# Expert slots from running counts made while routing, and mixer weights split while routing

### What does this kernel compute?

```python
x = x + 0.5 * moe(layernorm(x))
x = x + mixer(layernorm(x))
x = x + 0.5 * moe(layernorm(x))

def moe(h):                                   # T = 8192 tokens, 64 experts, top 8, capacity 128
    topk_p, topk_i = top_k(softmax(h @ gate_w.T), 8)
    topk_p = topk_p / sum(topk_p)
    pos = cumsum(onehot(topk_i)) - 1          # place of a token in its expert's queue, in token order
    # only the first 128 tokens of each expert are kept
    y = einsum(silu(dispatch @ w_gate) * (dispatch @ w_up), w_down)    # inner size 384
    return sum of y[expert, pos] * topk_p over the experts of a token with pos < 128

def mixer(h):                                 # inner size 1024
    xs, z = split(h @ W_in.T)
    xc = silu(causal_conv4(xs) + conv_b)
    a = softplus((xc @ W_x[:32].T) @ W_dt.T + b_dt)
    return (xc * a * silu(z)) @ W_out.T
```

### What does the change do?

The product in the routing now multiplies the choices of a tile of 128 tokens with two triangles of ones: for each expert it gives, per token, how many tokens of the tile up to it chose the expert, and how many after it did. ScalarE copies both to bf16 and SP stores them to a table in memory, one per tile, with two made-up tiles of constants around the real ones. The slot search loads the table (66 tiles on partitions), takes each tile's total, adds the totals of earlier tiles by a product, compares with the slot numbers, and finds tile and place of each slot by small products and comparisons, four experts at a time. The mixer's input weights are loaded and split during the routing, one piece of 512 columns per step, and no longer during the first slot search. A barrier is added behind the first routing.

```diff
+    counts1, counts2 = (nc.dram_tensor(f"counts{n}", [1 + T // P + PAIRS, 2, E, P], BF16, kind="Internal").ap()
+                        for n in (1, 2))
...
             with WeightRing(nc, moe_w, KD * IN, KI * D, "a") as ring:
-                find_slots(nc, T, L, E, ident, windows, slot_token, ring, mixer_w, "a")
+                find_slots(nc, T, E, marks, counts1, slot_token, ring, "a")
                 experts(nc, x_rows, tab1, x1, ring, T, E, D, KD, IN, KI, ident, slot_token, "a")
-            mixer(nc, x1, x2, out_rows, tab2, group, NG, KD, MC, R, PAST, E, D, L, mixer_w, w_out,
-                  conv_w, conv_b, b_dt, ident, win_bits, minus_half, gate_sb, windows)
+            mixer(nc, x1, x2, out_rows, tab2, counts2, group, count_rows, NG, KD, MC, R, PAST, E, D, L, T, mixer_w,
+                  w_out, conv_w, conv_b, b_dt, ident, marks, minus_half, gate_sb)
         with WeightRing(nc, moe_w, KD * IN, KI * D, "b") as ring:
-            find_slots(nc, T, L, E, ident, windows, slot_token, ring, None, "b")
+            find_slots(nc, T, E, marks, counts2, slot_token, ring, "b")
             experts(nc, x2, tab2, out_rows, ring, T, E, D, KD, IN, KI, ident, slot_token, "b")
...
+            def store_counts(i, b):
+                sp.wait_ge(counts_read[b], i + 1)
+                sp.dma_start(count_rows(counts1, b, i), cnt[b][:, :].rearrange("q (j t) -> q j t", j=GT))\
+                  .then_inc(counts_out[b], 16)
...
+                    mixer_w.load(sp, i * 2 + b, b)
+                if not known(i) or i < NG - 1:
+                    for b in range(2):
+                        sp.wait_ge(xn_made, (i * 2 + b + 1) * GT)
+                        sp.wait_ge(x1_out[b], i * 16 + 16)
+                        sp.dma_start(X[b][:, :, :], group(x_rows, b, i + 1)).then_inc(x_in[b], 16)
+                if not known(i) or i > 0:
+                    for b in range(2):
+                        store_counts(i - 1, b)
             run_passes(sp, NG, one_pass)
...
+            sp.wait_ge(rest_made, 1)
+            tiles = counts1.shape[0] - PAIRS
+            sp.dma_start(counts1[tiles:].rearrange("a h e t -> (h e) a t"),
+                         rest[:, :].rearrange("q (a t) -> q a t", a=PAIRS)).then_inc(rest_out, 16)
...
-                    dve.wait_ge(chosen_turned, s - 1)
-                    h = slice(64 * b, 64 * b + 64)
-                    dve.tensor_copy(windows[h, bass.ds((i - 1) * (GW // WIN), GW // WIN)],
-                                    chosen_ps[b][h, 0:GW // WIN])
             each(dve, body)
+            dve.wait_ge(counts_read[1], NG)
+            count_rest(dve, marks, cnt[1], rest).then_inc(rest_made, 1)
...
+                def keep_counts():
+                    act.wait_ge(chosen_turned, s - 1)
+                    wait(act, counts_out[b], (i - 1) * 16)
+                    act.activation(cnt[b][:, :], chosen_ps[b][:, :], ACT.Copy).then_inc(counts_read[b], 1)
                 if over(s):
+                    keep_counts()
                     return
...
+                if not early(s):
+                    keep_counts()
+                mixer_w.make_hi(act, s, i, b)
             each(act, body)
...
-                    turn_mask(pe, chosen_ps[b], rt[b], win_bits, b).then_inc(chosen_turned, 1)
+                    wait(pe, counts_read[b], i - 1)
+                    count_mask(pe, chosen_ps[b], rt[b], marks).then_inc(chosen_turned, 1)
                 if over(s):
...
+                if not over(s):
+                    mixer_w.make_lo(pool, s, b)
             each(pool, body)
             for b in range(2):
                 pool.wait_ge(table_out[b], 16 * NG)
+    nc.clear_and_free_semaphores(sems)
+    nc.all_engine_barrier()
...
-def turn_mask(pe, bank, router, win_bits, b):
-    n = P // WIN
+def count_mask(pe, bank, router, marks):
+    E = P // 2
     for j in range(GT):
-        mm = pe.matmul(bank[64 * b:64 * b + 64, j * n:(j + 1) * n], router.chosen[:, j, :],
-                       win_bits[:, :], start=True, stop=True)
+        for h, marked in enumerate((marks.up_to, marks.after)):
+            mm = pe.matmul(bank[h * E:(h + 1) * E, j * P:(j + 1) * P], router.chosen[:, j, :],
+                           marked, start=True, stop=True)
     return mm
+def count_rest(dve, marks, cnt, rest):
+    return dve.tensor_tensor(rest[:, :].rearrange("q (a t) -> q a t", a=PAIRS),
+                             marks.whole[:, :].rearrange("q (a t) -> q a t", a=1)
+                             .broadcast_to([P, PAIRS, P]),
+                             cnt[:, 0:PAIRS * P].rearrange("q (a t) -> q a t", a=PAIRS), ALU.subtract)
...
+    def load(self, sp, s, b):
+        wait(sp, self.lo_made, s - 1)
+        sp.dma_start(self.stage[b][:, :], self.chunk(self.w_in, s)).then_inc(self.landed[b], 16)
+    def make_hi(self, act, s, i, b):
+        act.wait_ge(self.landed[b], i * 16 + 16)
+        act.activation(self.chunk(self.in_hi, s), self.stage[b][:, :], ACT.Copy).then_inc(self.hi_made, 1)
...
+    def make_lo(self, pool, s, b):
+        pool.wait_ge(self.hi_made, s + 1)
+        pool.tensor_tensor(self.chunk(self.in_lo, s), self.stage[b][:, :], self.chunk(self.in_hi, s),
+                           ALU.subtract).then_inc(self.lo_made, 1)
...
+def find_slots(nc, T, E, marks, counts, slot_token, ring, tag):
...
+    TILES = T // P + PAIRS
+    QUAD = 4
+    PART = 16
...
-            def take(keys, best, n):
-                for r in range(n // TOP_K):
-                    eight = best[:, r * TOP_K:(r + 1) * TOP_K]
-                    rest = keys[:, r * TOP_K:]
-                    dve.max(eight, rest)
-                    dve.drain()
-                    dve.match_replace(rest, eight, rest, 0.0)
-                    dve.drain()
...
-            take(win_keys[:, :], best_win[:, :], CAP)
...
-            take(keys[:, :, :].rearrange("p c t -> p (c t)"), best[:, :], CAP)
...
-            take(both[:, :], final[:, :], CAP)
...
+            for n, landed in enumerate(counts_in):
+                of = slice(n * PART, (n + 1) * PART)
+                for h in range(2):
+                    rows = counts[1 - h:1 - h + TILES, h, of]
+                    sp.dma_start(cnt[0:TILES, h, of, :], rows).then_inc(landed, 16)
+            for n, landed in enumerate(counts_in):
+                of = slice(n * PART, (n + 1) * PART)
+                dve.wait_ge(landed, 32)
+                dve.tensor_copy(total[0:TILES, of], cnt[0:TILES, 0, of, P - 1]).then_inc(total_made, 1)
+            def begin(q):
+                for e in range(q * QUAD, (q + 1) * QUAD):
+                    last = dve.tensor_scalar(begun[0:TILES, e, :], marks.index[0:TILES, :],
+                                             before[0:TILES, e:e + 1], None, ALU.is_ge)
+                last.then_inc(begun_made, 1)
+            dve.wait_ge(before_done, 1)
+            dve.tensor_copy(before[0:TILES, :], before_ps[0:TILES, 0:E])
+            for q in range(2):
+                begin(q)
+            for q in range(E // QUAD):
+                if q + 2 < E // QUAD:
+                    begin(q + 2)
+                dve.wait_ge(number_done, q + 1)
+                wait(dve, slot_done, q - 1)
+                dve.tensor_tensor(within[q % 2][:, :, :],
+                                  number_ps[q % 3][:, :].rearrange("t (e s) -> t e s", e=QUAD),
+                                  marks.index[:, :].rearrange("t (e s) -> t e s", e=1)
+                                  .broadcast_to([P, QUAD, P]), ALU.is_le).then_inc(within_made, 1)
+            dve.wait_ge(slot_done, E // QUAD)
+            dve.tensor_scalar(virtual[:, :], slot_ps[:, 0:E], float(T + P), float(-GW), ALU.is_ge, ALU.mult)
+            dve.scalar_tensor_tensor(out=slot_token[:, :], in0=slot_ps[:, 0:E], scalar=float(-P),
+                                     in1=virtual[:, :], op0=ALU.add, op1=ALU.add)
+            pe.wait_ge(total_made, E // PART)
+            pe.matmul(before_ps[0:TILES, 0:E], marks.earlier[0:TILES, 0:TILES], total[0:TILES, :],
+                      start=True, stop=True).then_inc(before_done, 1)
+            def add_slots(q):
+                pe.wait_ge(within_made, q + 1)
+                for n in range(QUAD):
+                    e = q * QUAD + n
+                    pe.matmul(slot_ps[:, e:e + 1], begun[0:TILES, e, :], marks.tile[0:TILES, :],
+                              start=True, stop=False)
+                    mm = pe.matmul(slot_ps[:, e:e + 1], within[q % 2][:, n, :], marks.ones[:, :],
+                                   start=False, stop=True)
+                mm.then_inc(slot_done, 1)
+            for q in range(E // QUAD):
+                pe.wait_ge(begun_made, q + 1)
+                wait(pe, within_made, q - 2)
+                for n in range(QUAD):
+                    e = q * QUAD + n
+                    at = slice(n * P, (n + 1) * P)
+                    pe.matmul(number_ps[q % 3][:, at], cnt[0:TILES, 0, e, :], begun[0:TILES, e, :],
```

(197 more changed lines are left out.)

91 lines of the change are left out of this document (34 added, 57 removed).

### What did one profiled run look like?

The page is one execution under the profiler, slowest core; times in us unless marked ns, Lnnn a source line. Parts: engine busy times, 40 slices in busy tenths (PEclk is TensorE's granted clock), DMA queues, the critical chain, the costliest instruction groups (busy, mean ns, idle before and its releaser), DMA issues. The chain is left out here.

```text
span 3077.6 us, 34983 instructions
## 1 busy us (share of the span) xinstructions
PE 2647.0 (86%) x10754; PEld 1876.6 (61%) x10754; DVE 1699.5 (55%) x3194; ACT 1025.7 (33%) x1882; POOL 1329.6 (43%) x1499
## 2 busy tenths in 40 slices
PE   8822999999949999999999989999998059999997
PEld 7821555555537777777777777777776035555554
DVE  6876222222147777797777787777885841222221
ACT  4520111111134454454454544544553011111111
POOL 1131454445424554444554444544543034444553
PEclk9656999999979999999999999999998579999999
DMA  6642999999820111110111100111100349999996
GB/s 216 209 174 100 336 336 333 330 328 336 254 62 1 42 44 43 41 43 2 43 43 43 41 29 15 43 43 41 43 30 32 125 144 325 326 332 314 341 337 187
DMA packets 125505, 469.67 MB, mean 153 GB/s; under 512 B 14704, under 2 KB 14960, under 8 KB 124656
## 3 DMA queue, kind: packets, MB, share of 16 engines
q1 hardware_dynamic: 82416, 359.45, 32.2%
q0 software_dynamic: 43008, 109.34, 13.6%
HBM read 380.53 MB, written 88.21 MB: 152 GB/s over the span
## 5 line engine op out<-in xcount | busy, mean ns | idle before, releaser
L1345 PE MATMUL c_chunk<-c_xt_hi,w_in_hi 128*128 128x512 f32 x1024 | 417.2, 407 | 1.4 <-DVE c_xt_lo L1048 1.4
L1346 PE MATMUL c_chunk<-c_xt_lo,w_in_hi 128*128 128x512 f32 x1024 | 410.6, 401 | 0.0
L1347 PE MATMUL c_chunk<-c_xt_hi,w_in_lo 128*128 128x512 f32 x1024 | 409.8, 400 | 0.0
L1066 DVE SCALAR_TENSOR_TENSOR c_temp<-c_xs,c_taps,c_temp 128x512 f32<-128x512 f32 x384 | 372.6, 972 | 30.4 <-ACT c_temp L1232 8.2
L1295 POOL TENSOR_TENSOR c_half_lo<-c_gated,c_half_hi 128x512 fp32r<-128x512 f32 x128 | 199.4, 1557 | 267.8 <-ACT c_half_hi L1202 267.8
L1329 POOL TENSOR_TENSOR c_half_lo<-c_gated,c_half_hi 128x512 fp32r<-128x512 f32 x128 | 165.9, 1296 | 207.7 <-ACT c_half_hi L1210 207.7
L1385 PE MATMUL c_out<-c_w_out_hi,c_half_hi 128*128 128x512 f32 x512 | 217.8, 425 | 12.9 <-ACT c_half_hi L1210 12.9
L1347 PEld LDWEIGHTS c_chunk<-c_xt_hi,w_in_lo 128*128 128x128 f32 x1024 | 196.1, 191 | 47.8
L1345 PEld LDWEIGHTS c_chunk<-c_xt_hi,w_in_hi 128*128 128x128 f32 x1024 | 196.3, 192 | 46.2 <-DVE c_xt_lo L1048 1.8
L1346 PEld LDWEIGHTS c_chunk<-c_xt_lo,w_in_hi 128*128 128x128 f32 x1024 | 196.1, 192 | 44.2
L1386 PE MATMUL c_out<-c_w_out_lo,c_half_hi 128*128 128x512 f32 x512 | 214.0, 418 | 0.0
(11 more groups left out here) (211 smaller groups left out, 5177.9 us busy)
## 6 DMA issues: line engine op xcount, KB each, us to landing
ma_w<-moe_w SPq DMA_DIRECT2D x192, 768.0 KB, 7.1
mb_w<-moe_w SPq DMA_DIRECT2D x192, 768.0 KB, 7.4
r_x<-x SPq DMA_DIRECT2D x16, 1024.0 KB, 6.3
x<-r_x SPq DMA_DIRECT2D x16, 1024.0 KB, 6.9
c_x<-x SPq DMA_DIRECT2D x16, 1024.0 KB, 5.5
x<-c_x POOLq DMA_DIRECT2D x16, 1024.0 KB, 4.9
out<-c_x POOLq DMA_DIRECT2D x16, 1024.0 KB, 4.8
w_stage<-w_in SPq DMA_DIRECT2D x4, 1024.0 KB, 4.8
```

Source lines behind the costliest of these rows:

```text
L1066: conv = dve.scalar_tensor_tensor(out=t, in0=xs[m % 2][:, tap:tap + GW], scalar=taps[:, m, tap:tap + 1], in1=t, op0=ALU.mult, op1=ALU.add)
L1345: pe.matmul(bank, a[0], b[0], start=start, stop=False)
L1346: pe.matmul(bank, a[0], b[1], start=False, stop=False)
L1347: return pe.matmul(bank, a[1], b[0], start=False, stop=stop)
```

### How fast was the old version?

| what | us |
|---|---|
| median of 3 runs (lowest, highest) | 3088.03 (3087.55, 3094.76) |
| span of the profiled execution, whose own time is given only by this span | 3077.6 |
| PE / DVE / ACT / POOL busy | 2647.0 / 1699.5 / 1025.7 / 1329.6 |
| PE busy from 0 to 180 (routing), granted clock | 149.56, 0.80 |
| PE busy from 290 to 320 (experts begin), granted clock | 29.27, 0.99 |
| PE busy from 320 to 680 (experts), granted clock | 351.28, 1.00 |
| PE busy from 1000 to 2340 (mixer), granted clock | 1253.35, 0.96 |
| PE busy from 2390 to 2490 (second slot search), granted clock | 0.74, 0.50 |

### Faster or slower?

New time over old: 0.9758, so faster.

The changed kernel takes 3012.73 us in the median of 4 runs (3003.91 to 3014.47), the kernel before on the same chip 3087.79 us. The ratio is 0.9758, with a 95% interval of 0.9736 to 0.9781: faster by 75 us. The profiled execution of the changed kernel took 3014.47 us and spans 3012.9 us, against a span of 3077.6 before, so the two traces differ by 64.7 us.

What follows compares the result with a forecast made beforehand. The prediction took the kernel as bound by a single engine at a time, VectorE working alone in both slot searches while TensorE waits. Sum: 3088 - 99 + 29 + 8 + 6 = 3032 us, between 2998 and 3064.

Steps and rivals of the forecast that it cites:

- Both searches fall to 41 us: Both slot searches: 41 us each, from 91.9 and 89.4 us, so 51 and 48 us go, 99 together.
- The landing of the count table: Start of each slot search: loading the table until all parts have landed, estimated at 10 us.
- The 16 rounds: Slot search: 16 rounds of 16 small products at 0.1 us each, 1.6 us a round, 26 us in all.
- filling and finishing: Slot search: about 5 us to fill and to finish, beside the rounds.
- The routing loses 1.8 us in each of 16 steps: Routing: GpSimd's low part precedes the next step's power, delaying normalisation; 1.8 us for each of 16 steps, 29 us.
- The mixer's wider mask product: Mixer: the wider mask product adds about 0.5 us per step, 8 us, over the 0.29 us before.
- The stores of the last counts and the barrier: After both routings: last counts stored and read back, plus the barrier, 6 us.
- The way to the other side: Searches at 65 us (3 us rounds), routing losing 48, mask 12, ends 6: 3103 us; chance of slower 0.03.

### Why was the prediction right?

The time of 3012.7 us lies inside the range given, 2998 to 3064, and 19 us under the forecast of 3032. The main cause of the outcome: VectorE's slot searches of 91.9 and 89.4 us, during which TensorE stood still, became searches of 39.7 and 37.7 us, 104 us less on the critical path; 42 us of this went back to the first routing. With the searches by counts and the mixer weights' split left in the search, the kernel took 2996.0 us, and with the split moved but the old search 3115.8 us, against 3087.4 before. So the searches are the whole gain, and the move of the split as it was written is a loss. That the total came so near the forecast is in part luck: its terms were off by 5 to 13 us each, and the errors cancelled.

- **Both searches fall to 41 us, 99 us in all.** Right in sum, 104 us, but by luck in its parts. The landing of the count table was put at 10 us and took 17.0 and 15.0. The 16 rounds were put at 1.6 us each, 26 in all, as bound by TensorE's small products, and took 1.25 us each, 20 in all, bound by VectorE; filling and finishing took 2.7 us, not 5. In a round four comparisons take 0.73 us and the wide one 0.68 us, overlapped by some 0.15 us, and one follows the other without a gap. TensorE stayed at the granted clock of 0.50 (1.2 GHz) for both searches, and 20.2 us busy of 40, it did not set the time.
- **The routing loses 1.8 us in each of 16 steps, because GpSimd's low part stands ahead of the next power: 29 us.** The mechanism was right, the sum too small: 42.0 us, as the mean step went from 10.26 to 13.06 us. With the low part put behind the next power, all else kept, a step fell to 10.96 us and the kernel to 2985.3 us. That is 2.10 us a step, 31 us over the 15 distances, for the order alone. In the last 13 of them it is 1.78 us (12.75 against 10.97), nearly the 1.8 of the forecast; in the first two it is 8.3 us together, since there GpSimd also splits the two small weights (low parts of 2.34 and 2.41 us), which the forecast left out. The other 10.5 us of the 42 stayed with the order turned, and the forecast put them at nothing. That the forecast met 1.8 us is partly luck: it counted 1.1 us of low part and 1.03 us of power, 2.13 us, and did not say what hides the rest. In the trace these were 1.25 and 1.21 us, the shift 0.33 instead of 0.20, and ahead of them ScalarE's copy of the counts and high part took another 1.1 us.
- **What the 0.70 us a step are that stay with the order turned is not shown.** The counts by themselves make 0.19 us (a step of 10.45 us with the counts and without the split). A part may be TensorE's own pace: the last sixteen gate products of a step took 3.4 to 3.5 us or about 2.0 us, in the traces of all these kernels, and they were long in 7 of the 15 steps before, in 13 with the low part later. Steps with long products and no wait lasted 10.26 to 11.12 us before and 10.80 to 11.10 us with the low part later, much the same.
- **A lower clock as the cause of the longer routing.** The prediction did not name it, and it falls. In the changed kernel a step lasted 12.6 to 12.95 us whether its last sixteen gate products were long or short; where they were short, TensorE only waited longer, 3.3 to 3.5 us in place of 1.7 to 1.8. And with the split left in the search a step took 10.45 us at a granted clock of 0.59 (45 to 175 us), against 13.06 us at 0.55 with the change.
- **The mixer's wider mask product costs 8 us.** Wrong in size, and the forecast gave no working for its 0.5 us a step. Eight products of 128 columns took 0.41 us where four of 16 had taken 0.29: 0.12 us in each of 16 steps, 2 us. The stretch from the first slots to the last operation of the second routing even shortened by 5.2 us. That is not an effect of the change that these runs show: from the first to the second slots it took 2208.6 us before and 2214.2 us with the split moved alone, where the code of the stretch is the same, so it moves by 5.6 us by itself.
- **The stores of the last counts and the barrier cost 6 us.** Too much. The gaps ahead of the two searches grew by 1.0 and 0.0 us, and from the last copy of the logits to the end of the first routing it took 6.4 us before and after.
- **The way to the other side, rounds of 3 us at the low clock.** The low clock came, the 3 us did not, as VectorE, not TensorE, was the bound.

So 13 us too little loss for the routing stood against 13 us too much for the mixer, 5 too much for the ends and 5 us too little gain for the searches; that leaves some 9 us between the forecast gain of 56 us and the 64.7 us by which the spans of the two traces differ. Another 10 us lie between this and the difference of the medians, 75 us, since runs of one kernel spread by 11 to 16 us: the trace of before is, by its span of 3077.6 us, of the fastest run (3078.75 us), that of the changed kernel of its slowest (3014.47 us).

The two parts of the change do not add up by themselves: the new search alone gave -91.4 us (2996.0 against 3087.4), the move of the split alone +28.4 us, together -63.0, but measured were -75 us. The difference is mainly a collision of the split with the new search. With the split beside it, its comparisons of four experts took 8.91 us instead of 0.73 while GpSimd's two low parts of 4.5 us ran, and from the last part of the table to the slots it took 43.7 us instead of 22.7. The search by top-eights lost only 2.0 us to the same work (91.9 against 89.9 us), all in one comparison of integers. That is 18.7 us that the move frees with the new search and not with the old; against it, a routing step grew by 2.80 us with both parts where the parts alone made 0.19 and 2.37, 3.6 us over the routing. The 15 us left are near the 12 measured, within the spread of the runs. The Trainium skill, SBUF — State Buffer, section "SBUF: two separate sides", says that VectorE and GpSimd share a port pair as an exclusive lock, taken by a VectorE operation in a two-port mode or, against a GpSimd operation that reads SBUF, with two inputs in SBUF, and that whoever comes second waits for the whole instruction of the first. The trace agrees: 8.91 us beside 8.96 us of GpSimd, the first comparison 4.13 us long to the end of GpSimd's first low part, and no loss for the comparison with an input in PSUM (0.68 us in both). No run here tests the lock by itself; it is read from these times. So for the new search there is a reason to take the split elsewhere, but where it was put it cost more than it freed: 3012.7 us against 2996.0 with the split left in the search. Only behind the next power did the move pay, with 2985.3 us.

### What carries over to other kernels?

Work that is moved to an idle engine has to be placed behind what that engine owes to the next step, not ahead of it: here 1.25 us of low part per step, on an engine that was busy for 27% of the time (45 to 175 us), cost 2.1 us a step until it was put behind the power. When a search that held one engine for 90 us is spread over two, look again at what ran beside it, as the faster instructions may share a port that the slow ones did not. In a sum of terms, read which engine bounds a loop from durations of both: in the trace of before, four VectorE operations of 128x64 took 0.74 us and one of 128x512 0.69 to 0.82 us, so an estimate of some 1.5 us a round was in reach (1.25 measured), and the products that the forecast priced were not the bound.

### What did the runs show of the hardware?

VectorE's product of the exponentials with the mask, both inputs in SBUF, took three times as long whenever it began beside GpSimd's low part. The groups of VectorE from 45 to 175, before, with the change, and with the low part put later:

```profile
L116 DVE TENSOR_TENSOR r_rt_expd<-r_rt_expd,r_rt_chosen 128x256 f32<-128x256 f32 x13 | 5.8, 445 | 11.0 <-ACT r_rt_expd L319 10.5
```

```profile
L116 DVE TENSOR_TENSOR r_rt_expd<-r_rt_expd,r_rt_chosen 128x256 f32<-128x256 f32 x10 | 14.1, 1410 | 29.8 <-ACT r_rt_expd L383 29.8
```

```profile
L116 DVE TENSOR_TENSOR r_rt_expd<-r_rt_expd,r_rt_chosen 128x256 f32<-128x256 f32 x12 | 5.2, 429 | 7.0 <-ACT r_rt_expd L383 6.8
```

With the low part later, another operation of VectorE meets it: the four shifts of the logits took 2.0 to 2.3 us in place of 0.74 in most steps. What this costs there was not tried. In the search by top-eights, the maxima and replacements beside the same work of GpSimd kept their times, as the 2.0 us lost there are one comparison (2.21 us in place of 0.23).

In the routing the granted clock was 1.00 (2.4 GHz) from 20 to 40 us and 0.50 (1.2 GHz) from 160 to 180 us of the changed kernel, and eight gate products took 1.97 us in the first stretch and 1.94 us in the second. The last sixteen of a step come in two lengths, and these do not follow the granted clock of their stretch either: 3.51 us at a granted 1.00, and 1.98 us from 140 to 160 us at 0.59. So in this trace, whose matmul ends are modelled, the pace of the routing's products is not to be read from the granted clock; why it changes stays open. The last two rows are the waits of the transposes, the longer one behind the short sixteen, the shorter one behind a step in which they took 3.51 us.

```profile
27.85 1.97 PE L475 MATMUL r_logit<-gate_sb,r_xt 128*128 128x64 f32 x8
...
32.91 3.51 PE L475 MATMUL r_logit<-gate_sb,r_xt 128*128 128x64 f32 x16
...
149.93 1.98 PE L475 MATMUL r_logit<-gate_sb,r_xt 128*128 128x64 f32 x16
...
155.78 1.97 PE L431 MATMUL r_turn<-ident,r_xn 128*128 128x128 f32 x8 [3.52 <-ACT r_xn L398]
...
168.58 1.96 PE L431 MATMUL r_turn<-ident,r_xn 128*128 128x128 f32 x8 [1.79 <-ACT r_xn L398]
...
170.47 1.94 PE L475 MATMUL r_logit<-gate_sb,r_xt 128*128 128x64 f32 x8
```
